# The next group's aggregation and RMS root row moved inside the iterations that run no expert blocks

**Profiler page.** How to read it: one execution, slowest core, us unless ns; L and a number is a source line. 1 busy time by engine, 2 the same in 40 slices (tenths; PEclk the granted TensorE clock), 3 DMA queues, 4 the chain that set the end, 5 groups by cost and what they waited for, 6 DMA issues and landing times. The chain is left out here.

```text
span 1886.1 us, 33798 instructions
## 1 busy us (share of the span) xinstructions
PE 1685.9 (89%) x11755; PEld 1544.8 (82%) x11755; DVE 1171.8 (62%) x2599; ACT 1100.0 (58%) x1935; POOL 626.5 (33%) x625
## 2 busy tenths in 40 slices
PE   5999988988999999999999999999899997578871
PEld 4778777877999998998988899988899987578861
DVE  2656556644666756667766676785566775366563
ACT  2576556545776666776666666666576764244430
POOL 0100110461000545021376222246512247474165
PEclk8999999989999999999999999999999998798995
DMA  6264522343444646545666555565645467698895
GB/s 209 79 212 157 179 96 90 137 146 127 163 132 146 208 174 230 171 143 169 234 241 227 169 165 165 190 208 190 231 149 174 138 235 276 232 300 299 304 358 176
DMA packets 189961, 359.70 MB, mean 191 GB/s; under 512 B 20528, under 2 KB 98272, under 8 KB 189664
## 3 DMA queue, kind: packets, MB, share of 16 engines
q1 hardware_dynamic: 164976, 290.37, 45.7%
q0 software_dynamic: 24576, 67.14, 10.2%
q10 hardware_dynamic: 240, 0.03, 0.0%
HBM read 344.88 MB, written 154.14 MB: 265 GB/s over the span
## 5 line engine op out<-in xcount | busy, mean ns | idle before, releaser
L652 POOL DMA_INDIRECT xs<-late,slot x256 | 263.3, 1029 | 174.1 <-DMA late<-xn2d 99.3
L1278 PE MATMUL O<-W_hi,act_hi 128*128 128x256 f32 x1024 | 302.3, 295 | 20.9 <-DVE act_lo L1116 20.9
L684 POOL TENSOR_TENSOR rrms<-ms,neg_half 128x4 f32<-128x4 f32 x32 | 36.4, 1139 | 833.0 <-DVE ms L1075 833.0
L666 POOL DMA_INDIRECT late<-ys,slot x256 | 255.5, 998 | 167.6 <-issue 89.2
L1279 PE MATMUL O<-W_lo,act_hi 128*128 128x256 f32 x1024 | 286.8, 280 | 0.0
L1280 PE MATMUL O<-W_hi,act_lo 128*128 128x256 f32 x1024 | 286.7, 280 | 0.0
L850 ACT ACTIVATE gelu<-F,b_of 128x256 f32<-128x256 f32 x340 | 142.6, 470 | 214.8 <-PE F L1280 197.1
L1116 DVE TENSOR_TENSOR act_lo<-y,act_hi 128x512 fp32r<-128x512 f32 x256 | 176.4, 689 | 147.1 <-ACT act_hi L753 147.0
L1278 PE MATMUL F<-bT_hi,w_in 128*128 128x256 f32 x680 | 215.9, 317 | 26.8 <-DMA w_in<-w1d 25.6
L747 ACT ACTIVATE y<-y,cols 128x512 f32<-128x512 f32 x256 | 183.2, 716 | 91.4 <-DVE y L1111 91.4
L1278 PE MATMUL A<-agg_hi,W_hi 128*128 128x512 f32 x512 | 210.3, 411 | 11.8 <-DVE y L1111 11.6
(11 more groups left out here) (168 smaller groups left out, 3985.1 us busy)
## 6 DMA issues: line engine op xcount, KB each, us to landing
w_in<-w1d SPq DMA_DIRECT2D x170, 512.0 KB
w_in<-w2d SPq DMA_DIRECT2D x170, 512.0 KB
xb<-xs SPq DMA_DIRECT2D x170, 256.0 KB
ys<-late SPq DMA_DIRECT2D x170, 256.0 KB
b_in<-b2d SPq DMA_DIRECT2D x170, 128.0 KB
x_in<-in_x_dram SPq DMA_DIRECT2D x32, 512.0 KB, 7.6
xn2d<-xn SPq DMA_DIRECT2D x32, 512.0 KB, 4.2
x2d<-x SPq DMA_DIRECT2D x32, 512.0 KB, 3.0
```

The costliest lines, as they stand in the source:

```text
L652: pool.indirect_dma_start(xs_dram[c % 2], bass.IndirectOffsetOnAxis(ap=slot[:, c % 3, t, k:k + 1], axis=0), xst[:, g % 3, b, :], None).the ...
L666: pool.indirect_dma_start(yg[:, u % 4, k, :], None, ys_dram[c % 2], bass.IndirectOffsetOnAxis(ap=slot[:, c % 3, (g - g0) * GB + b, k:k + 1 ...
L684: pool.tensor_tensor(rrms[:, :], ms[:, 1, :], neg_half[:, :], ALU.pow).then_inc(S["powr"], 1)
L1278: pe.matmul(dst, hi, m_hi, start=start, stop=False, skip_group_check=True)
```

**Starting point.**

| what | before |
| --- | --- |
| median of 3 runs | 1873.94 us |
| profiled execution: its time | 1887.86 us |
| profiled execution: its span | 1886.1 us |
| PE busy | 1685.9 us (89%) |
| PEld busy | 1544.8 us (82%) |
| DVE busy | 1171.8 us (62%) |
| ACT busy | 1100.0 us (58%) |
| POOL busy | 626.5 us (33%) |

**Computes.**

```python
xn  = layernorm(x)
agg = epsilon * xn + adj @ xn                 # 128x128 adjacency per graph
h   = agg @ W1 + b1                           # 256 -> 1024
h   = silu(h * rsqrt(mean(h*h) + 1e-6) * rms_weight)
x2  = x + h @ W2 + b2                         # 1024 -> 256
t   = layernorm(x2)                           # tokens
x3  = x2 + t + sum_over_top2( weight * expert(t) )   # 8 experts: gelu(t @ w1 + b1) @ w2 + b2
```

**Patch.** In iterations 0 to 9 the order of the instructions of TensorE, ScalarE and VectorE is another. TensorE aggregates group `n` after `hidden(7)`, ahead of the last six projections, does the quadratic form among those projections, and makes the root row of group `n` at the end of the iteration, not after `hidden(1)` of the next. ScalarE normalises the rows of group `n` ahead of the token rows of group `q`, and copies the root row at the end. VectorE scales two tiles before the statistics of the sums, and does the routing, and the last two parts of the slot placement that lay inside the iteration, after the root's diagonal. The old order stands unchanged in the `else` branches. The weight splits of iterations 0 to 3 still follow all of this in their engines. The diff, cut to the new branches and waits:

```diff
@@ -406,6 +406,10 @@
         def behind_block(it):
 
             return burst(it) and not plan.turned_first(it)
+
+        def ahead(it):
+
+            return 0 <= it < NG - 1 and not plan.at(plan.run, it)
...
+                if ahead(it):
+                    if it == 0:
+                        copy_rms(0)
                     silu(0)
                     high(0)
                     fill_bias()
                     silu(1)
                     high(1)
                     silu(2)
                     high(2)
+                    norm_rows()
                     silu(3)
                     high(3)
+                    if prv:
+                        norm_sums()
+                        copy_xT(0)
                     silu(4)
                     high(4)
+                    if prv:
+                        copy_xT(1)
                     silu(5)
                     silu(6)
+                    if prv:
+                        residual()
                     silu(7)
                     for c in range(KC):
                         copy_agg(c)
+                    high(5)
+                    high(6)
+                    high(7)
+                    copy_rms(n)
+                else:
...
+                if ahead(it):
+                    if it == 0:
+                        rms_diagonal(0)
+                    if prv:
+                        add_residual(q)
+                    scaled(0)
+                    scaled(1)
+                    turned_adjacency()
+                    shift_rows(n)
+                    low(0)
+                    scaled(2)
+                    low(1)
+                    if prv:
+                        sum_stats(q)
+                    scaled(3)
+                    low(2)
+                    if prv:
+                        shift_sums(q)
+                    scaled(4)
+                    low(3)
+                    if placed is not None:
+                        place_slots(placed, 1)
+                    scaled(5)
+                    low(4)
+                    if placed is not None:
+                        place_slots(placed, 2)
                     scaled(6)
+                    if placed is not None:
+                        place_slots(placed, 3)
+                    if prv:
+                        take_logits()
+                    scaled(7)
+                    for c in range(KC):
+                        aggregate_low(c)
+                    if n + 1 < NG:
+                        row_stats(n + 1)
                     low(5)
+                    square_form(n)
                     low(6)
+                    mean_squares(n)
                     low(7)
+                    rms_diagonal(n)
+                    if placed is not None:
+                        place_slots(placed, 4)
+                        place_slots(placed, 5)
+                    if routed is not None:
+                        for part in range(3):
+                            route(routed, part)
+                else:
...
                         if gnn:
                             pe.wait_ge(S["rb"], g + 1)
+                            placed = plan.route.get(q)
+                            if placed is not None:
+                                pe.wait_ge(S["rc"], RC * placed + 1)
...
                 def rms_rows(g):
                     pe.wait_ge(S["diag"], g + 1)
                     placed = plan.route.get(g - 1)
-                    if placed is not None and not burst(g - 1):
+                    if placed is not None and not burst(g - 1) and not ahead(g - 1):
                         pe.wait_ge(S["rc"], RC * placed + 1)
+                    if ahead(g - 1):
+                        if g >= 2:
+                            pe.wait_ge(S["lg"], g - 1)
+                        pe.wait_ge(S["P"], K(g, 1))
...
-                        if burst(it):
+                        if burst(it) or ahead(it):
                             pe.wait_ge(S["rb"], n + 1)
...
+                if ahead(it):
                     hidden(0)
                     hidden(1)
+                    if it == 0:
+                        rms_rows(0)
                     adjacency()
                     hidden(2)
                     hidden(3)
                     project(0)
                     hidden(4)
                     project(1)
+                    if prv:
+                        tokens(0)
                     hidden(5)
+                    if prv:
+                        tokens(1)
+                    hidden(6)
+                    if prv:
+                        logits()
+                    hidden(7)
+                    aggregate(0)
+                    aggregate(1)
                     project(2)
                     project(3)
                     gram_rows(0)
                     gram_rows(1)
+                    project(4)
+                    project(5)
+                    sum_squares()
+                    project(6)
                     project(7)
+                    rms_rows(n)
+                else:
...
```

More of the change, by code:

```diff
@@ L800, in copy_xT @@
                     act.activation(xT[:, c, :], X[1 - c][:, :], ACT.Copy).then_inc(S["xT_sb"], 1)
-                if gnn and not burst(g - 1):
-                    copy_rms(g)
-                if gnn:
+                if ahead(it):
+                    if it == 0:
+                        copy_rms(0)
                     silu(0)
@@ L809, in body @@
                     high(1)
-                if prv:
-                    norm_sums()
-                if gnn:
                     silu(2)
                     high(2)
-                if prv:
-                    copy_xT(0)
-                if gnn:
+                    norm_rows()
                     silu(3)
                     high(3)
-                if nxt:
-                    norm_rows()
-                if gnn:
+                    if prv:
+                        norm_sums()
+                        copy_xT(0)
@@ L823, in body @@
                     silu(4)
                     high(4)
[L825 to L828, removed]
+                    if prv:
+                        copy_xT(1)
                     silu(5)
-                    high(5)
                     silu(6)
-                    high(6)
+                    if prv:
+                        residual()
                     silu(7)
-                    high(7)
-                if nxt:
@@ L836, in body @@
                     for c in range(KC):
                         copy_agg(c)
+                    high(5)
[3 more added lines that the diff above has]
+                else:
+                    if gnn and not burst(g - 1) and not ahead(g - 1):
+                        copy_rms(g)
+                    if gnn:
+                        silu(0)
+                        high(0)
+                        fill_bias()
+                        silu(1)
+                        high(1)
+                    if prv:
+                        norm_sums()
+                    if gnn:
+                        silu(2)
+                        high(2)
+                    if prv:
+                        copy_xT(0)
+                    if gnn:
+                        silu(3)
+                        high(3)
+                    if nxt:
+                        norm_rows()
+                    if gnn:
+                        silu(4)
+                        high(4)
+                    if prv:
+                        copy_xT(1)
+                        residual()
+                    if gnn:
+                        silu(5)
+                        high(5)
+                        silu(6)
+                        high(6)
+                        silu(7)
+                        high(7)
+                    if nxt:
+                        for c in range(KC):
+                            copy_agg(c)
@@ L1117, in low, with turned_adjacency @@
                                       ALU.subtract).then_inc(S["act_lo"], 1)
[L1119 to L1129, removed]
+                def turned_adjacency():
                     dve.wait_ge(S["adjT"], n + 1)
@@ L1134, in body, with take_logits @@
                                       eps_ident[:, :].unsqueeze(1).broadcast_to([P, GB, N]), ALU.add).then_inc(S["adj_sb"], 1)
[L1135 to L1165, removed]
+                def take_logits():
                     c = plan.chunk_of_group[q]
@@ L1169, in body, with aggregate_low @@
                     dve.tensor_copy(lg[:, t0:t0 + GB, :], X[1][:, 0:GB * NE].rearrange("p (t e) -> p t e", t=GB)).then_inc(S["lg"], 1)
-                if gnn:
-                    scaled(6)
[L1172 to L1176, removed]
+                def aggregate_low(c):
+                    dve.wait_ge(S["agg_hi"], K(n, c))
+                    dve.tensor_tensor(agg_lo[:, c, :], X[c][:, :], agg_hi[:, c, :].bitcast(F32), ALU.subtract).then_inc(S["agg_lo"], 1)
@@ new lines, in body @@
+                if ahead(it):
[24 more added lines that the diff above has]
+                        place_slots(placed, 2)
```

(172 more changed lines are left out.)

**Forecast.** The prediction took TensorE to bound iterations 0 to 9, busy 36.1 of 39 us in an ordinary one. Its terms, 10 + 4 + 6 - 2.5, with some overlap about 15 us slower, gave 1889 us, range 1870 to 1901.

**Effect.** New time over old: 1.012, so slower.

The changed kernel takes 1897.51 us (median of 4 runs, 1895.81 to 1906.60), beside 1874.63 us for the kernel before (median of 4 runs, 1873.08 to 1881.89). The ratio is 1.012, 95% interval 1.0093 to 1.0147: slower by 22.9 us, within an interval of 17 to 28 us.

What follows compares the result with a forecast made beforehand.

Steps and rivals of the forecast that it cites:

- Ordinary iterations gain almost nothing: Iterations 0 to 9, TensorE: scaled-tile and low-part waits (1.09, 0.75 us) go, token wait grows from 0.49 to near 2.4 us.
- The splits cost 2.5 us each, 10 in all: Iterations 1 to 4, VectorE: expert split of 2.49 us now precedes residual and first scaled tile; about 2.5 us each, 10 in all.
- Routing and slot placement cost 4 us: Routing, 3.8 us of VectorE work, moves to iteration 6's end, where the count waits: about 3 us; slot placement 1 more.
- The scatter iterations cost perhaps 3 us each: Iterations 8 and 9: GpSimd nearly full, its scatter behind sum statistics about 4 us later after the root row; perhaps 3 each.
- Iteration 10 gets back 2.5 us: Iteration 10, after the reordered iterations: gets back about 2.5 us.
- The strongest way to the other side: Token wait stays at 0.5 us, splits hide, nearly 2.5 us come off ten iterations: 1849 us; chance of faster 0.14.
- overlap: Across the summed losses and gain of iterations 0 to 10: some overlap, leaving about 15 us.

**Why the prediction was right, and where a term was off.**

The forecast was 1889 us, slower, in a range of 1870 to 1901; the kernel took 1897.5 us, slower by 1.2%. The direction and the mechanisms held, but one term was too small, two were too large, and that their sum came out so near is luck.

**Main cause.** The new order takes short waits of TensorE from the ten iterations, and two pieces of work that it leaves in front of the first scaled tile and in front of GpSimd's scatters cost more than that. One is the split of the experts' weights, which comes between the closing root row and the next iteration's first scaled tile. The other is the statistics of the sums, which come late, and on which GpSimd's scatters wait. With the split moved into idle time, iterations 0 to 10 lasted 440.9 us and not 455.1; with the statistics of iterations 8 and 9 directly behind the residual, 441.8 us; with both, 424.8 us, against 440.7 in the kernel before. The whole kernel then took 1868.6 us, 0.56% less than before. So the two places cost 30 us there, and without them the new order is about 16 us below the kernel before. Of these 16, 5 lie in iterations 8 and 9, where the statistics then stand earlier than in the kernel before; whether that kernel would gain as much by moving them was not measured.

**Ordinary iterations gain almost nothing: held for the waits.** It was said that the waits for the scaled tile and for its low part go, and that the token wait (that of the token transposes for rows that ScalarE normalises) grows to 2.4 us, as ScalarE normalises the next group's rows first. In iteration 5 the wait measured 2.61 us and was the only one; idle time was 2.58 us before and 2.61 after. The length fell all the same, from 37.4 to 35.1 us, with a granted clock of 0.95 before and 1.00 after: a gain that the forecast had no term for. With the tokens' rows put first on ScalarE, and the statistics early in all iterations, on top of the two moves just named, the token wait went and the kernel took 1853.4 us, though two thirds of that wait came back elsewhere.

**The splits cost 2.5 us each, 10 in all: right in kind.** Iterations 1 to 4 became 7.4 us longer (149.1 to 156.5), 7.0 of it idle time. The wait for the scaled tile was 2.40 us in each, against 1.09 before. Put into idle time instead, the splits gave back 13.1 us in these four iterations, 9.1 of it idle time. So the splits cost 13 and not 10, and the rest of the new order was worth 5.7 us there, where the forecast had next to nothing.

**Routing and slot placement cost 4 us: about half.** The count of the routing did wait 3.71 us on VectorE, but iteration 6 had also lost a wait of 2.24 us for `agg_lo`; iterations 6 and 7 together are 2.2 us longer. The slot placement showed at the start of iteration 8, where the scaled tile's wait is 2.49 us and not 1.09.

**The scatter iterations cost perhaps 3 us each: this is the term that was mis-sized.** Six were forecast; they became 7.6 and 3.1 us longer, 10.7 together, and TensorE's idle time in them grew by 4.8 and 4.7. The forecast took the statistics to come about 4 us later after the root row. GpSimd's idle time ahead of the power of the sums grew from 7.0 to 13.0 us in iteration 8, which the slot placement delays as well, and from 6.6 to 11.7 us in iteration 9. In iteration 9 VectorE had the residual done at 390.89 us in the kernel before and took the statistics up 3.6 us later:

```profile
392.55 1.41 DVE L1111 SCALAR_TENSOR_TENSOR y<-A,cols,rb 128x512 f32<-128x512 f32 x2 [1.66 <-issue]
...
394.47 1.40 DVE L1055 BATCH_NORM_STATS2 stats<-x 128x6 f32<-128x256 f32 x4
```

In the changed kernel it had the residual done at 400.84 us and took them up 8.7 us later, at 409.50. Of the 5.1 us more, 2.9 are idle time ahead of the first two scaled tiles, as TensorE starts the hidden units that they scale only behind the closing root row, and about 2.1 are the third scaled tile and the low parts that now come first. Nothing later takes this up, since the loop closes through GpSimd itself: its root power comes behind the last scatter. The estimate also took GpSimd to be nearly full, at 28.2 of 39 us, which is 72%. It was not full: with the statistics early, the same 24 scatters fitted into an iteration of 37.0 us.

**Iteration 10 gets back 2.5 us: the number held, its reason in part.** It became 3.0 us shorter. Its root row is ready, and the wait of 0.67 us for the scaled tile is gone, but all its waits together fell by only 0.7 us; the other 2.3 go with the granted clock, 0.96 before and 1.00 after.

**The strongest way to the other side** was that the token wait stays at 0.5 us and the splits hide, at 1849 us. It needed another order than the change has: with the splits in idle time, the statistics early and the token rows first, the kernel took 1853.4 us.

**The sum.** With 15 us forecast, iterations 0 to 10 show 14.4: 7.4 behind the splits (10 forecast), 2.2 at routing and placement (4), 10.7 at the scatters (6), less 3.0 in iteration 10 (2.5) and 3.0 in iterations 0 and 5 together, which had no term. The four terms add up to 17.5 us; the forecast took off 2.5 for overlap, which no run shows as such. The scatters came out 4.7 us above their term, and everything else together 7.8 us below: that this left about as much as the overlap took off, so that 14.4 lies so near 15, is luck. The measured loss of 22.9 us (interval 17 to 28) is larger; up to iteration 30 the traces place 16.5 us of it, and the rest stays open.

**What to carry to other kernels.**

When a step that closes an iteration moves earlier, look at everything that each engine's program still has between that step and the next iteration's first use of it: a split of 2.5 us that was free behind the old order made TensorE wait 2.4 us behind the new one. An engine that is far from busy can still set the pace, if its work starts late and ends a loop; ask what starts it, not how full it is. A wait that the profile puts down to one engine can be removed by moving work within the engines' orders, but count what comes back at the next wait (here two thirds); the idle time of the same engine elsewhere in the iteration (here 2.2 us on ScalarE and 2.5 us on VectorE) says where work can go.

**What the runs showed of the hardware.**

TensorE's granted clock did not follow from the waits of an iteration alone. With both moves, iterations 1 to 5 have one wait of 2.6 us each, and the granted clock is 0.95 in every second one, which is then 1.5 us longer (36.6 and 35.1 us). With the tokens first, each of the five has waits of 1.4 us in all, none over 1.1, and the clock is 1.00 in all five. The stretches, first with both moves, then with the tokens first (columns: window, us, PE, PEld, DVE, ACT, POOL, clock, DMA share, GB/s):

```profile
85.90:122.50 36.60, 33.87 (x216) 30.11 (x215) 22.96 (x52) 23.15 (x42) 3.36 (x3) 0.95 0.56 194
122.50:157.60 35.10, 32.37 (x216) 28.97 (x215) 22.96 (x52) 23.11 (x42) 3.36 (x3) 1.00 0.58 203
```

```profile
84.20:118.30 34.10, 32.73 (x217) 28.99 (x216) 22.84 (x53) 22.71 (x41) 3.38 (x4) 1.00 0.60 210
```

Short waits alone don't keep the clock up, though. In iteration 5 of the kernel before, the four waits are 1.09 us at most and 2.58 in all, and the granted clock is 0.95. It falls there some 9 us behind the wait of 0.49 us at 244.80, the last one ahead of it, and 0.8 us behind the 16 matmuls of 8 columns that score the tokens:

```profile
251.57 1.95 PE L1420 MATMUL X<-cols,xT 128*128 128x8 f32 x16
...
255.33 0.63 PE L1278 MATMUL A<-agg_hi,W_hi 128*128 128x512 f32 x1
255.76 0.63 PE L1279 MATMUL A<-agg_lo,W_hi 128*128 128x512 f32 x1
```

In iterations 1 and 3 of that kernel the same matmuls stand behind much the same waits, and the clock is 1.00. What parts such iterations no run here shows.

Between the changed kernel and the one before, the lengths outside the waits even out (398.4 and 399.4 us), so the clock isn't the cause of the loss in sum; but 5.3 of the 14.2 us that the split's move gave in iterations 0 to 10 lie outside the waits. A fall of the clock behind a wait looks so in the changed kernel's TensorE timeline, behind the 3.22 us wait of iteration 4:

```profile
216.67 0.63 PE L1382 MATMUL A<-agg_hi,W_lo 128*128 128x512 f32 x1
217.09 0.63 PE L1380 MATMUL A<-agg_hi,W_hi 128*128 128x512 f32 x1
...
220.79 0.39 PE L1381 MATMUL A<-agg_lo,W_hi 128*128 128x512 f32 x1
221.02 0.40 PE L1382 MATMUL A<-agg_hi,W_lo 128*128 128x512 f32 x1
```

The starts of matmuls of 512 columns lie 0.42 us apart at first, which is the level of 1.2 GHz, and 0.23 us later, at 2.4 GHz. The Trainium skill ("TensorE: Matmul & The Clock Gate", section "Wait — 56ns, not 53.3ns?") gives 426.7 ns from start to start for 512 columns at the low level and 215.7 ns at the high one. The trace agrees at the low level; at the high one it shows some 230 ns.

VectorE didn't pass over an instruction that waits. In iteration 9 of the changed kernel it stood idle for 3.53 us ahead of the first scaled tile, with the residual's sums done; the statistics, which needed only those, ran 5 us later:

```profile
399.56 1.28 DVE L1085 TENSOR_TENSOR x<-O,x_in 128x512 f32<-128x512 f32 x2
404.37 0.75 DVE L1147 SCALAR_TENSOR_TENSOR y<-A,cols,rb 128x512 f32<-128x512 f32 x1 [3.53 <-PE A L1382]
...
409.50 1.40 DVE L1091 BATCH_NORM_STATS2 stats<-x 128x6 f32<-128x256 f32 x4
```

The Trainium skill ("TensorE: Matmul & The Clock Gate", section "Architectural detail: the array is 16× 32×32, not 1× 128×128") has ScalarE and VectorE as strictly first in, first out. The trace agrees for VectorE, with the 3.53 us that it stood idle. Moving the statistics up in the program made iterations 8 and 9 about 16 us shorter (94.7 to 79.0 us).
